# Partial sums of a state space scan: added by GpSimd or by accumulating transfers, and a loop written out

### What does this kernel compute?

```python
dt = softplus(z @ dt_w.T + dt_b)
BC = z @ x_proj_w.T;  Bm, Cm = BC[..., :16], BC[..., 16:]
dA = exp(dt[..., None] * A)
dBz = (dt * z)[..., None] * Bm[:, :, None, :]
_, h = associative_scan(combine, (dA, dBz), axis=1)   # h_t = dA_t * h_(t-1) + dBz_t
y = einsum('bldn,bln->bld', h, Cm) + z * Dp
```

### Which lines change?

GpSimd no longer adds ScalarE's copies one by one. `part` and the two staging tiles become twice as wide and hold two states each. States 0 and 1 are written straight into `part`; each later pair is added to it by one transfer issued by GpSimd with an add (`accum_op`), five in a chunk, each 512 KB. The merge then adds the two halves of `part` and the result into `acc`, at step 2 of the next chunk and not at step 0. ScalarE waits for the transfer of four states before. All 16 chunks of phase 1 are written out. Many entries of `STEPS` move by one to some steps, and the table of ones is set by a memset and not loaded.

```diff
-    ... dve_slot=61, pool_lost=(42, 44), pool_sum=(53, 55), pool_dt=(56, 61), pool_u=(62, 63), pool_x1x=37, pool_scatter=63,
-    ... pool_merge=0, pool_add=15,
+    ... dve_slot=59, pool_lost=(41, 46), pool_sum=(52, 56), pool_dt=(54, 56), pool_u=(56, 63), pool_x1x=41, pool_scatter=63,
+    ... pool_merge=2, pool_adds=(30, 38, 46, 54, 62),
...
-            part = sb("part", [P, DI])
-            staged = [sb(f"staged{i}", [P, DI]) for i in range(2)]
+            part = sb("part", [P, 2, DI])
+            staged = [sb(f"staged{i}", [P, 2, DI]) for i in range(2)]
...
-            def iterations(eng, iteration):
-                for i in range(-2, 2):
-                    iteration(i, i % 2)
-                if NCH > 4:
-                    with eng.Fori(0, (NCH - 4) // 2) as k:
-                        iteration(k * 2 + 2, 0)
-                        iteration(k * 2 + 3, 1)
-                for i in range(NCH - 2, NCH + 2):
+            def iterations(iteration):
+                for i in range(-2, NCH + 2):
                     iteration(i, i % 2)
...
-                def add(i, n):
-                    pool.wait_ge(s["act_folded"], folds_by_act(i, n, T_ACT))
-                    if n > 1:
-                        pool.wait_ge(s["part_added"], i * ADDS + (n - 1))
-                    pool.tensor_tensor(part[:, :], part[:, :], staged[n % 2][:, :], ALU.add).then_inc(s["part_added"], 1)
+                def add(i, j):
+                    pool.wait_ge(s["act_folded"], folds_by_act(i, 2 * j + 1, T_ACT))
+                    pool.sem_inc(passed_pool, 1)
+                    if some(v := i * (16 * ADDS) + 16 * (j - 1)):
+                        pool.wait_ge(s["part_added"], v)
+                        pool.sem_inc(passed_pool, 1)
+                    pool.dma_start(part[:, :, :], staged[j % 2][:, :, :], accum_op=ALU.add).then_inc(s["part_added"], 16)
                 def merge(i):
-                    pool.wait_ge(s["part_added"], i * ADDS + ADDS)
+                    pool.wait_ge(s["part_added"], i * (16 * ADDS) + 16 * ADDS)
+                    pool.tensor_tensor(part[:, 0, :], part[:, 0, :], part[:, 1, :], ALU.add).then_inc(s["merged"], 1)
+                    pool.wait_ge(s["merged"], 2 * i + 1)
                     pool.wait_ge(s["dve_folded"], folds_by_dve(i, NS - 1, T_ACT))
-                    pool.tensor_tensor(acc[:, T_ACT, :], acc[:, T_ACT, :], part[:, :], ALU.add).then_inc(s["merged"], 1)
+                    pool.tensor_tensor(acc[:, T_ACT, :], acc[:, T_ACT, :], part[:, 0, :], ALU.add).then_inc(s["merged"], 1)
...
-                    if n > 2:
-                        act.wait_ge(s["part_added"], i * ADDS + (n - 2))
-                    to = acc[:, t, :] if t != T_ACT else part[:, :] if n == 0 else staged[n % 2][:, :]
+                    if n > 4 and n % 2 == 0:
+                        act.wait_ge(s["part_added"], i * (16 * ADDS) + 16 * (n // 2 - 2))
+                    to = acc[:, t, :] if t != T_ACT else part[:, n, :] if n < 2 else staged[n // 2 % 2][:, n % 2, :]
```

More of the change, by code:

```diff
@@ L28 @@
 STEPS = dict(
[L29 to L36, removed]
+    pe_xT=(0, 2), pe_gate_in=(3, 6, 7, 9, 12, 13, 16, 17), pe_bc=(21, 22), pe_dt=(24, 25, 27, 28, 29, 30, 35, 36), pe_bcT=39, pe_out=(19, 20, 22, 23),
+    pe_x1T=(31, 32), pe_gate_up=(38, 39, 42, 45, 47, 48, 49, 51, 52, 54, 56, 58), pe_down=(6, 9, 10, 12, 14, 16, 17, 18), pe_xlT=(33, 38),
+    pe_logits=44, pe_counts=49, act_ss=20, act_xn=30, act_hT=(3, 4), act_gate=(6, 9, 14, 18), act_bc=24, act_dt=(26, 29, 32, 38), act_e=(30, 40),
+    act_rounded=(33, 42), act_ln=45, act_c_tok=41, act_p_ss=26, act_x1n=31, act_hnT=(34, 35), act_ffn_gate=(38, 44, 46, 51, 55, 58), act_row=25,
+    act_xlT=(33, 38), act_probs=49, act_base=55, dve_z=(6, 9, 13, 17), dve_x1=(21, 24), dve_gate=(38, 44, 47, 50, 53, 57),
+    dve_gate_up=(39, 45, 48, 51, 54, 58), dve_row=(12, 19), dve_r_stats=20, dve_r_aggr=21, dve_logits=45, dve_choice=47, dve_slot=59,
+    pool_lost=(41, 46), pool_sum=(52, 56), pool_dt=(54, 56), pool_u=(56, 63), pool_x1x=41, pool_scatter=63, pool_a_rsqrt=34, pool_p_rsqrt=33,
+    pool_r_rsqrt=29, pool_b_rsqrt=54, act_first_fold=7, act_save=3, act_fold=9, pool_merge=2, pool_adds=(30, 38, 46, 54, 62),
 )
@@ L52, in constants_layout @@
     columns, o = {}, 0
-    for name, n in (("ident", P), ("earlier", P), ("ones", P), ("rank", NE), ("base", NE), ("keep", NCH + 1), ("token", NT)):
+    for name, n in (("ident", P), ("earlier", P), ("rank", NE), ("base", NE), ("keep", NCH + 1), ("token", NT)):
         columns[name] = (o, o + n)
@@ L256, in build @@
             ON_DVE = [(n, t) for n in range(NS) for t in range(NT) if (n, t) not in ON_ACT]
-            ADDS = LAST
+            ADDS = LAST // 2
             def folds_by_act(i, n, t):
@@ L354, in iteration @@
                             sp.dma_start(chunk_rows(out_rows, c), base_out).then_inc(s["base_stored"], 16)
-                iterations(sp, iteration)
+                iterations(iteration)
                 sp.wait_ge(s["base_stored"], 16 * NCH)
@@ L406, in again @@
                     pool.tensor_tensor(rs["b"][:, :], vv["b"][:, :], inv_sqrt[:, :], ALU.pow).then_inc(s["b_rs"], 1)
-                def add(i, n):
-                    pool.wait_ge(s["act_folded"], folds_by_act(i, n, T_ACT))
-                    if n > 1:
-                        pool.wait_ge(s["part_added"], i * ADDS + (n - 1))
-                    pool.tensor_tensor(part[:, :], part[:, :], staged[n % 2][:, :], ALU.add).then_inc(s["part_added"], 1)
+                def add(i, j):
[5 more added lines that the diff above has]
+                    pool.dma_start(part[:, :, :], staged[j % 2][:, :, :], accum_op=ALU.add).then_inc(s["part_added"], 16)
                 def merge(i):
-                    pool.wait_ge(s["part_added"], i * ADDS + ADDS)
+                    pool.wait_ge(s["part_added"], i * (16 * ADDS) + 16 * ADDS)
+                    pool.tensor_tensor(part[:, 0, :], part[:, 0, :], part[:, 1, :], ALU.add).then_inc(s["merged"], 1)
+                    pool.wait_ge(s["merged"], 2 * i + 1)
                     pool.wait_ge(s["dve_folded"], folds_by_dve(i, NS - 1, T_ACT))
-                    pool.tensor_tensor(acc[:, T_ACT, :], acc[:, T_ACT, :], part[:, :], ALU.add).then_inc(s["merged"], 1)
+                    pool.tensor_tensor(acc[:, T_ACT, :], acc[:, T_ACT, :], part[:, 0, :], ALU.add).then_inc(s["merged"], 1)
                 def side(i, par, n):
-                    if on("scan", i):
-                        if n >= at["pool_add"] + 4 and (n - at["pool_add"]) % 4 == 0 and (n - at["pool_add"]) // 4 <= LAST:
-                            add(i, (n - at["pool_add"]) // 4)
+                    if on("scan", i) and n in at["pool_adds"]:
+                        add(i, at["pool_adds"].index(n) + 1)
                     if on("feed", i) and n == at["pool_merge"]:
@@ L480, in _ @@
                 pool.tensor_scalar(w_in_s[:, :, :], w_in_s[:, :, :], 0.5, 1.0, ALU.mult, ALU.mult).then_inc(s["in_halved"], 1)
-                iterations(pool, iteration)
+                iterations(iteration)
             @block.scalar
@@ L559, in fold @@
                             act.wait_ge(s["a_free"], v)
-                    if n == 0 and t == T_ACT and some(v := i):
+                    if n == 0 and t == T_ACT and some(v := i * 2):
                         act.wait_ge(s["merged"], v)
-                    if n > 2:
-                        act.wait_ge(s["part_added"], i * ADDS + (n - 2))
-                    to = acc[:, t, :] if t != T_ACT else part[:, :] if n == 0 else staged[n % 2][:, :]
+                    if n > 4 and n % 2 == 0:
+                        act.wait_ge(s["part_added"], i * (16 * ADDS) + 16 * (n // 2 - 2))
+                    to = acc[:, t, :] if t != T_ACT else part[:, n, :] if n < 2 else staged[n // 2 % 2][:, n % 2, :]
                     act.wait_ge(s["ht_ready"], 64 * i + 4 * n + t + 1)
@@ L690, in route @@
                         last.then_inc(s["base_ready"], 1)
-                iterations(act, iteration)
+                iterations(iteration)
             @block.vector
@@ L703, in _ @@
                 dve.tensor_scalar(row_index[:, :, D + 1], row[:, :, D + 1], 1.0, NOWHERE, ALU.mult, ALU.add).then_inc(s["zero_tile"], 1)
-                dve.tensor_copy(ones_b[:, :], cst[:, columns["ones"][0]:columns["ones"][1]])
+                dve.memset(ones_b[:, :], 1.0)
                 dve.tensor_copy(earlier_b[:, :], cst[:, columns["earlier"][0]:columns["earlier"][1]])
@@ L874, in route @@
                         dve.tensor_tensor(slot_i[:, :], slot_f, over[:, :], ALU.add).then_inc(s["a_free"], 1)
-                iterations(dve, iteration)
+                iterations(iteration)
             @block.tensor
@@ L983, in feed @@
                             pe.wait_ge(s["dve_folded"], len(ON_DVE) * (c + 1))
-                            pe.wait_ge(s["merged"], (c + 1))
+                            pe.wait_ge(s["merged"], 2 * (c + 1))
```

(3 more changed lines are left out.)

### Where does the old version spend its time?

How to read it: one execution, slowest core, us unless ns; L and a number is a source line. 1 busy time by engine, 2 the same in 40 slices (tenths; PEclk the granted TensorE clock), 3 DMA queues, 4 the chain that set the end, 5 groups by cost and what they waited for, 6 DMA issues and landing times. The chain is left out here.

```text
span 2831.4 us, 39542 instructions
## 1 busy us (share of the span) xinstructions
PE 2344.7 (83%) x10912; PEld 1562.2 (55%) x10912; DVE 2311.4 (82%) x3154; ACT 1627.1 (57%) x2956; POOL 2093.5 (74%) x1719
## 2 busy tenths in 40 slices
PE   5758797979797979797979797979796766999997
PEld 2445454646464546454645464545464543888886
DVE  2889999898989998999899989999999952466564
ACT  4657575757575757575757575757574521555442
POOL 0888979897989798979897979797989931122232
PEclk8869898989898989898989898989898887999998
DMA  7111102020202020202020202020101010323220
GB/s 230 53 36 40 52 24 68 24 69 24 67 24 69 23 68 24 69 24 68 24 69 24 68 24 69 24 68 24 60 23 60 16 52 28 109 66 104 76 77 31
DMA packets 84918, 152.19 MB, mean 54 GB/s; under 512 B 8876, under 2 KB 60402, under 8 KB 84672
## 3 DMA queue, kind: packets, MB, share of 16 engines
q1 hardware_dynamic: 78528, 132.83, 14.9%
q0 software_dynamic: 6144, 16.56, 1.6%
HBM read 115.38 MB, written 34.34 MB: 53 GB/s over the span
## 5 line engine op out<-in xcount | busy, mean ns | idle before, releaser
L373 POOL TENSOR_TENSOR ub<-u,b_all 128x512 f32<-128x512 f32 x1024 | 1283.7, 1277 | 174.7 <-DVE h L764 135.4
L764 DVE TENSOR_TENSOR_SCAN h<-dA,carry,ub 128x512 f32<-128x512 f32 x1024 | 1293.2, 1273 | 57.1 <-POOL ub L373 34.0
L535 ACT ACTIVATE dA<-dt,A 128x512 f32<-128x512 f32 x1024 | 695.9, 689 | 558.5 <-DVE h L764 536.1
L886 PE MATMUL hB<-cst,h 128*128 128x128 f32 x4096 | 678.4, 303 | 265.7 <-DVE h L764 195.3
L886 PEld LDWEIGHTS hB<-cst,h 128*128 128x128 f32 x4096 | 522.5, 155 | 609.6 <-issue 363.6
L741 DVE SCALAR_TENSOR_TENSOR acc<-hB,c_tok,acc 128x512 f32<-128x512 f32 x768 | 562.0, 732 | 106.9 <-PE hB L886 101.4
L1324 POOL DMA_INDIRECT out<-y,rows x64 | 73.3, 1145 | 273.7 <-DVE y L1288 259.1
L892 PE MATMUL aB<-z,w_dt_s 128*128 128x512 f32 x480 | 230.3, 602 | 16.9 <-ACT u L616 14.6
L413 POOL TENSOR_TENSOR part<-part,staged 128x512 f32<-128x512 f32 x176 | 224.7, 1277 | 0.8 <-ACT staged L566 0.6
L892 PE MATMUL pB<-hnT,w_fg_s 128*128 128x512 f32 (+1 forms) x384 | 203.1, 655 | 1.9 <-ACT hnT L659 1.8
L892 PE MATMUL pB<-w_fd_s,gu 128*128 128x256 f32 (+1 forms) x768 | 202.2, 394 | 0.9 <-DVE work L793 0.8
(11 more groups left out here) (188 smaller groups left out, 3647.6 us busy)
## 6 DMA issues: line engine op xcount, KB each, us to landing
b_all<-b_scratch SPq DMA_DIRECT2D x128, 512.0 KB, 4.6
b_all<-in_w SPq DMA_DIRECT2D x16, 1024.0 KB, 8.0
slots_dram<-row SPq DMA_DIRECT2D x16, 520.0 KB, 8.5
rows<-slots_dram SPq DMA_DIRECT2D x16, 520.0 KB, 3.7
xa<-in_x SPq DMA_DIRECT2D x16, 512.0 KB, 3.8
xp<-in_x SPq DMA_DIRECT2D x16, 512.0 KB, 6.9
out<-xlT SPq DMA_DIRECT2D x16, 512.0 KB, 3.3
w_dt_s<-in_w_dt SPq DMA_DIRECT2D x1, 1024.0 KB, 7.7
```

Of the source, the lines that this page charges most:

```text
L373: pool.tensor_tensor(ub[n % 2][:, d, :], u[par][:, d, :], b_all[:, n % 8, :], ALU.mult).then_inc(s["ub_ready"], 1)
L535: act.activation(dA[dA_bank(k)][:, :], dt[par][:, db, :], ACT.Exp, scale=A[:, db, n:n + 1]).then_inc(s["da_ready"], 1)
L764: dve.tensor_tensor_scan(h[n % 2][:, db, :], dA[dA_bank(k)][:, :], ub[n % 2][:, db, :], carry[:, k:k + 1], ALU.mult, ALU.add).then_inc(s[" ...
L886: last = pe.matmul(to[:, k * rows:(k + 1) * rows], tile, ident[0:rows, 0:rows], start=True, stop=True, is_transpose=True)
```

### How long did it take before?

| | |
|---|---|
| time, median of 3 runs | 2819.09 us (2813.97 to 2824.69) |
| profiled execution | 2833.25 us, its span 2831.4 us |
| mean granted TensorE clock | 0.903 |
| TensorE matmul busy | 2344.7 us (83%) |
| VectorE busy | 2311.4 us (82%) |
| GpSimd busy | 2093.5 us (74%) |
| ScalarE busy | 1627.1 us (57%) |
| DMA bytes | 152.19 MB, mean 54 GB/s |

### What was expected?

The prediction took phase 1 to set the time, with VectorE and GpSimd side by side. From 2819 us it took 25 us for writing out and 5 us for relief and moved steps: 2789 us, range 2745 to 2830 us.

### Faster or slower?

The kernel needs nearly the same time, 0.47% more.

The kernel after took 2834.47 us in the median of 16 runs (2823.58 to 2844.99), the kernel before 2820.11 us beside it (2811.91 to 2825.25). The ratio is 1.0047, 95% interval 1.0032 to 1.0062: slower by half a per cent, where 1.1% faster had been forecast. The profiled execution has a span of 2839.5 us against 2831.4 us.

What follows compares the result with a forecast made beforehand.

Steps and rivals of the forecast that it cites:

- The relief and the moved steps may give some 5 us more: Phase 1: GpSimd's lighter load and the moved table steps together save some 5 us beyond writing out the loop.
- GpSimd's relief of 7 us a chunk: GpSimd in phase 1: loses additions worth 14.0 us a chunk, gets back 7.0 us for one addition and five issues.
- little of it is on the path: Phase 1: VectorE's scan waited only 17.3 us for GpSimd's products in twelve chunks; most idle time, 79.9 us, awaits TensorE's transposes.
- 25 us for writing out: Phase 1 loop: writing it out takes away the jumps, twelve chunks at 2.1 us less, 25 us.
- The estimate of 2.1 us a chunk: Phase 1: saving per chunk without the loop, from 141.5 us for a looped chunk and 139.4 us for one written out.
- The late merge taken as even: Chunk turns: merge two steps later, up to 3.8 us later on GpSimd, but GpSimd can get there earlier; no net change.
- 9 us for an adding transfer: Phase 1 transfers into `part`: 512 KB with an add lands in about 9 us, within the 17.6 us before the next.
- The rival of the forecast: Phase 1: adding transfers of 20 us or more delay ScalarE's copies, transposes and VectorE; about 3030 us; slower given 0.18.

### Why was the prediction wrong?

**The main cause.** Besides the merge, the change moves 45 of the 54 entries of the table by which the side work stands between the scans, and this costs more than the rest of the change gives. With the loop written out and GpSimd's additions kept, the old table took 0.994 of the time of before (0.9924 to 0.9957) and the new table 1.0081 (1.0052 to 1.0110). With transfers and the merge at step 0 it was 0.9925 and 1.0047. So the table costs 1.2 to 1.4%, some 35 to 40 us. Without it the rest of the change, its merge put at step 0, gives 0.75%, most of it (0.6%) by writing out the loop; 1.2% less 0.75% leaves the measured +0.47%. VectorE works about 129 us in every chunk of every kernel; what differs is how long it waits: in twelve chunks its folds waited 110.3 us for TensorE's transposes, not 79.9 us, and its scans 16.4 us for ScalarE's dA, not 0.3 us.

**"The relief and the moved steps may give some 5 us more": this step failed.** The forecast took relief and moved steps together as a gain of 5 us, without a sum for either; the moved steps cost 35 to 40 us. Four of them, put into the written-out kernel with the old table (two dt products one step earlier, the scaling of x at step 30 and not 40, an exponential and a rounding earlier), raised it from 0.994 to 1.0018. Two delays came with them, in each of twelve chunks. A product for dt on TensorE now stands ahead of four transposes, and a fold waits 1.40 us for them. The scaling of x stands in a stretch of steps in which ScalarE had no time left (busy for 24.93 of 25.00 us in the kernel before), and a scan waits 1.35 us for its dA. In the kernel after the two waits are 1.40 and 1.17 us; with the old table neither is there.

The four are most of what the whole middle of the table costs by the ratios (1.0032); the moved end of the chunk makes the rest, up to 1.0081. In the traces, one of each kernel, they are a smaller part: a chunk takes 139.96 us with the old table, 140.86 us with the four entries, 141.34 us with the middle and 143.30 us with the whole new table. By what mechanism the moved end costs its part was not shown.

**GpSimd's relief of 7 us a chunk, and that little of it is on the path: right.** With the transfers swapped in on the old table and the merge kept at step 0, GpSimd was busy for 7.6 us a chunk less and waited 7.0 us longer, and the time went from 0.994 to 0.9925, within the intervals.

**25 us for writing out: the direction was right, the size not.** Written out alone the kernel gained 0.6%, about 17 us. The estimate of 2.1 us a chunk compared a chunk of the loop with the written-out chunk 14. But chunk 14 doesn't have the normalization of the chunk two ahead, which every chunk of the loop has. With the loop written out and nothing else changed, chunk 14 took 139.4 us and the twelve chunks before it 140.0 us, so 0.6 us of the 2.1 us was missing work; the loop cost 1.5 us a chunk (141.5 to 140.0 us), 18 us in twelve.

**The late merge taken as even: right for the kernel after, but by luck.** The reason given was that GpSimd, with less to add, can get there earlier. With the merge at step 0 and all else as after, the ratio did stay at 1.0047, but by the new table only. On the old table, with the same relief, GpSimd comes late out of its scatters, and the two steps cost 1.5% (0.9925 to 1.0077): VectorE waited 4.9 us at a turn from chunk to chunk for the sums, and 2.5 us with the merge at step 0. The new table's one gain is that it hides this. Which of its entries does so stays open: with the end of the new table and the middle of the old one the wait was still 1.5 to 3.6 us a turn, ratio 1.0049.

**9 us for an adding transfer: too high, and without effect.** It landed in 4.7 us in the median, like the plain transfer of the same 512 KB. The rival of the forecast, a transfer of 20 us or more that holds up ScalarE's copies, fell: the longest took 8.2 us. The Trainium skill, "DMA: Bandwidth & Descriptors", section "Anatomy of one DMA — SWDGE (gpsimd) path", fits 2.0 us plus the bytes at 436 GB/s, which would be an estimate of 3.2 us for 512 KB; the trace has 4.7 us for a transfer that also adds, and the trace decides.

### What carries over to other kernels?

Before costing an exchange of engines, look at who waits for whom: GpSimd was already waiting for VectorE 103.3 us in twelve chunks, so what it is relieved of becomes more waiting. In a software pipeline written as a table of steps, a moved entry is a change of its own: add up the side work of each engine between two of its deadlines and compare it with the interval of the engine that sets the pace, since the average load (58% for ScalarE here) doesn't show it. A window over just these steps does: it would have shown ScalarE with 0.07 us free in 25 us. When two chunks are compared to price a loop, check first that they hold the same work.

### What did the runs show of the hardware?

An adding transfer from SBUF to SBUF of 512 KB lands in 4.7 us, as fast as a plain broadcast load of that size, while the DMA queues of GpSimd take 9.3% of the engines' time instead of 1.6%. Its issue is recorded with 0.88 us on GpSimd in the median; from the start of an issue to the start of GpSimd's next instruction it was 0.72 us in the median and 0.59 us at the least:

```profile
L409 POOL DMA_DIRECT2D part<-staged x80: 784/880/1128, 116.0 to 2294.3; - x80
```

A jump of a loop is not free: ScalarE waited 4.26 us for its next instruction at one of them, and with the loop's jumps about 17 us of the time went. The Trainium skill, "Advanced Engine Details and Errata", section "Control Flow Timing", puts an unconditional branch at about 51 ns and a compare-and-branch at about 108 ns; this gap is some forty times the longer one, so the branch itself is not what takes the time. What fills the gap was not measured.

Recorded lengths on GpSimd can mislead. On the old table with transfers and the late merge, its products have a mean of 1404 ns in the list of groups, against 1274 ns with additions. But the spans overlap in the timeline:

```profile
1157.17 1.77 POOL L360 TENSOR_TENSOR ub<-u,b_all 128x512 f32<-128x512 f32 x1
1158.42 2.83 POOL L442 TENSOR_TENSOR dt<-dt,work 128x1024 f32<-128x1024 f32 x1
```

From start to start it is 1.25 us, no more than elsewhere. A slower GpSimd beside running transfers can't be concluded from the mean, and in the kernel after, with the same transfers, the mean is 1289 ns.
